# A decoder layer on one core: routing by groups of four tiles, rows scattered to expert-major memory, slots loaded by SyncE

**Profiler page.** How to read it: one execution, slowest core, us unless ns; L and a number is a source line. 1 busy time by engine, 2 the same in 40 slices (tenths; PEclk the granted TensorE clock), 3 DMA queues, 4 the chain that set the end, 5 groups by cost and what they waited for, 6 DMA issues and landing times.

```text
span 278.9 us, 5255 instructions
## 1 busy us (share of the span) xinstructions
PE 229.3 (82%) x1527; PEld 184.3 (66%) x1528; DVE 166.6 (60%) x399; ACT 146.9 (53%) x422; POOL 165.6 (59%) x202
## 2 busy tenths in 40 slices
PE   2799999999999999874003999999999998995750
PEld 2767656777777777653002999898889897882550
DVE  0178799999999999864896553233333332331571
ACT  1144557677667776664262666565556555540041
POOL 0237776776777676452045477777777777762260
PEclk9999999999999999999555799999999999997795
DMA  7999200000000000001000111111111111312822
GB/s 248 311 385 422 92 2 2 9 13 9 19 9 14 9 9 12 19 9 28 1 2 19 39 49 47 51 53 50 54 47 56 48 52 52 52 42 74 257 75 75
DMA packets 16144, 19.65 MB, mean 70 GB/s; under 512 B 2336, under 2 KB 13600, under 8 KB 15872
## 3 DMA queue, kind: packets, MB, share of 16 engines
q1 hardware_dynamic: 13200, 14.07, 14.8%
q0 software_dynamic: 2496, 5.12, 6.8%
q10 hardware_dynamic: 432, 0.28, 0.4%
HBM read 14.80 MB, written 4.65 MB: 70 GB/s over the span
## 4 chain that ended last, share of the span: by engine, by line
PE 46%; POOL 23%; DVE 11%; issue 9%; DMA 6%; ACT 2%; SPq 1%; ACTq 0%; POOLq 0%; DVEq 0%
POOL expert_rows L765 11%; POOL xg L770 11%; PE bank L458 5%; PE bank L440 5%; PE bank L358 5%; PE bank L419 4%; PE bank L433 4%; DMA xg<-x_rows,src_row 2%; PE bank L387 2%; PE bank L539 2%; PE bank L496 2%; DVE rowsel L971 2%; PE bank L514 2%; PE bank L506 2%; DMA early<-expert_rows 2%
## 5 line engine op out<-in xcount | busy, mean ns | idle before, releaser
L1009 DVE TENSOR_TENSOR qu<-kv,bank 128x384 f32<-128x384 f32 x39 | 21.6, 555 | 55.0 <-PE bank L506 54.6
L770 POOL DMA_INDIRECT xg<-x_rows,src_row x39 | 38.9, 997 | 16.3 <-issue 10.7
L765 POOL DMA_INDIRECT expert_rows<-yx,dst_row x39 | 38.5, 986 | 15.5 <-issue 10.7
L664 ACT ACTIVATE early<-wgu_sb 128x768 f32 x39 | 32.9, 843 | 19.4 <-issue 13.1
L731 POOL TENSOR_TENSOR kv<-qk,vn 128x1024 f32<-128x1024 f32 x16 | 31.6, 1973 | 14.6 <-DVE qk L880 14.6
L514 PE MATMUL bank<-wdn_sb,qu 128*128 x234 | 35.7, 289 | 1.0 <-DVE yx L1004 0.6
L496 PE MATMUL bank<-xgT,early 128*128 128x128 f32 x234 | 34.5, 285 | 0.7 <-ACT xgT L672 0.5
L506 PE MATMUL bank<-xgT,early 128*128 128x128 f32 x234 | 33.2, 279 | 0.0
L514 PEld LDWEIGHTS bank<-wdn_sb,qu 128*128 128x128 f32 x234 | 29.1, 191 | 5.2 <-issue 4.1
L668 ACT ACTIVATE kv<-bank 128x384 f32<-128x384 f32 x39 | 19.2, 491 | 24.5 <-PE bank L496 24.5
L496 PEld LDWEIGHTS bank<-xgT,early 128*128 128x128 f32 x234 | 30.2, 198 | 2.6 <-issue 2.6
(11 more groups left out here) (163 smaller groups left out, 470.1 us busy)
## 6 DMA issues: line engine op xcount, KB each, us to landing
wgu_sb<-in_wgu SPq DMA_DIRECT2D x1, 3072.0 KB, 13.9
early<-expert_rows SPq DMA_DIRECT2D x8, 256.0 KB, 4.5
wdn_sb<-in_wdn SPq DMA_DIRECT2D x1, 1536.0 KB, 16.0
x_all<-in_xn SPq DMA_DIRECT2D x4, 256.0 KB, 7.9
x_rows<-x_all SPq DMA_DIRECT2D x16, 64.0 KB, 1.5
out_rows<-early SPq DMA_DIRECT2D x4, 256.0 KB, 2.2
xT_sb<-in_xT SPq DMA_DIRECT2D x3, 256.0 KB, 7.9
xg<-x_rows,src_row POOLq DMA_INDIRECT x39, 2.6
```

Source lines behind the costliest of these rows:

```text
L664: act_f(wb[:, u, :], wgu_sb[:, bass.ds(e * (2 * FP), 2 * FP)], ACT.Copy).then_inc(S["wb_ready"], 1)
L765: g.indirect_dma_start(y_dram, bass.IndirectOffsetOnAxis(ap=dst_row[:, t:t + 1], axis=0), yx[:, t % UNR, :], None).then_inc(y_scattered[t ...
L770: g.indirect_dma_start(xg[:, j % UNR, :], None, x2_dram, bass.IndirectOffsetOnAxis(ap=src_row[:, j:j + 1], axis=0)).then_inc(xg_loaded[j % ...
```

**Old kernel.**

| what | value |
|---|---|
| time, median of three runs | 280.6 us |
| the profiled execution's own time | 280.84 us |
| its span in the profile | 278.9 us |
| PE busy | 229.3 us (82%) |
| VectorE (DVE) busy | 166.6 us (60%) |
| GpSimd (POOL) busy | 165.6 us (59%) |
| ScalarE (ACT) busy | 146.9 us (53%) |

**Reference program.**

```python
x = layernorm(x + linear_attention(x, Wq, Wk, Wv, Wo, bo))    # chunks of 128, running sum of k^T v
x = layernorm(x + cross_attention(x, ctx, ctx, ...))          # softmax over 32 context rows, causal mask
def ffn(x):                                                   # 8 experts, 128 -> 352 -> 128
    probs = softmax(x @ router_w)
    w, idx = top_k(probs, 2); w = w / w.sum()
    return sum_k w[k] * (silu(x @ gate[idx[k]]) * (x @ up[idx[k]])) @ down[idx[k]]
x = layernorm(x + ffn(x))
```

**Patch.** Routing goes by groups of four tiles. For three of the groups it is done inside the attention loop, on VectorE and PE; the group's numbers give each row a place in a memory of eight regions, one per expert, and GpSimd scatters each row of x2 twice to that memory, with the address to which its result has to return. These regions are filled with empty records first. SyncE loads a slot as 128 rows that lie one behind another. Nine slots, full tiles of the first two groups, run before the scatters of the last two groups have to be through. The last loads are split over two queues, and the last half of the final normalization takes its inverse root by Newton steps on VectorE. The old routing (the lines behind the attention loop on all engines) is gone. The core of the diff; the bodies of the slot loops keep their matmuls:

```diff
+NSL1 = 9
+NSL2 = NSLOT - NSL1
+CAP = NTOK
+NXD = E * CAP + P
+REC = D + 2
...
-            for t in range(NT):
-                sp.wait_ge(S["x2_ready"], t + 1)
-                sp.dma_start(x2_dram[t * P:(t + 1) * P, :], x2_all[:, t, :]).then_inc(S["x2_stored"], 16)
+            sp.wait_ge(S["empty_ready"], 1)
+            xd_tiles = xd_rows.rearrange("(n p) c -> p n c", p=P)
+            for lo in range(0, NXD // P, 43):
+                sp.dma_start(xd_tiles[:, lo:lo + 43, :], empty_rec[:].unsqueeze(1).broadcast_to([P, 43, REC])).then_inc(S["filled"], 16)
+
+            for j in range(NSLOT):
+                if j == 0:
+                    sp.wait_ge(S["tb1_ready"], 1)
+                    for b in (0, 1):
+                        sp.wait_ge(dispatched[b], 16 * TOPK * TPB)
+                if j == NSL1:
+                    sp.wait_ge(S["tb2_ready"], 1)
+                    for b in (2, 3):
+                        sp.wait_ge(dispatched[b], 16 * TOPK * TPB)
+                row = sp.value_load(rowi[0:1, j:j + 1], min_val=0, max_val=E * CAP)
+                if j >= UNR:
+                    sp.wait_ge(S["xgt_ps"], j - UNR + 1)
+                    sp.wait_ge(S["dst_ready"], j - UNR + 1)
+                sp.dma_start(xg[:, j % UNR, :], xd_rows[bass.ds(row, P), :]).then_inc(xg_loaded[j % UNR], 16)
...
+            for q in (0, 2):
+                sp.dma_start(yk[:, 4 * q:4 * q + 4], yv[:, 4 * q:4 * q + 4]).then_inc(y_ld[q], 16)
...
+            def rank(b):
+
+                pe.wait_ge(S["hot_ready"], b + 1)
+                wait(pe, S["pos_ready"], b)
+                if b < 2:
+                    pe.wait_ge(S["sblk_ready"], sums(11 + b * TPB))
+                if b == 2:
+                    pe.wait_ge(S["tb1_ready"], 1)
+                if b == 3:
+                    pe.wait_ge(S["qu_ready"], NT)
+                mm(rank_of(b), onesb, cum[:, b % 2, :, 0:TPB + 1].rearrange("p e n -> p n e"), start=True, stop=False)
+                mm(rank_of(b), strictb, hotc[:, b % 2, :, 1:].rearrange("p e n -> p n e"), start=False, stop=True).then_inc(S["rank_ps"], 1)
...
-                    estep(i, u)
-            with pe.Fori(2, NIT) as i:
+                    j = UNR * i + u
+                    if j >= 1:
+                        gate(i, u)
+                    if j != NSL1:
+                        turn(i, u)
+                    if j >= 1:
+                        up(i, u)
+                    if j == 2:
+                        rank(3)
+                        pe.wait_ge(S["tb1_ready"], 1)
+                    if j == NSL1 + 2:
+                        pe.wait_ge(S["tb2_ready"], 1)
+                    if j >= 2:
+                        down(i, u)
+                    if j == NSL1:
...
+            def dispatch(t):
+
+                pool.wait_ge(S["pos_ready"], t // TPB + 1)
+                for k in range(TOPK):
+                    g.indirect_dma_start(xd_dram, bass.IndirectOffsetOnAxis(ap=posi[:, k, t:t + 1], axis=0),
+                                         x2e[:, t, k:k + D + 1], None).then_inc(dispatched[t // TPB], 16)
...
+            def records():
+
+                pool.wait_ge(S["ld_tables"], 16)
+                for k in range(TOPK):
+                    g.tensor_copy(x2e[:, :, k * (D + 1):k * (D + 1) + 1], c32[:, C_TOK + k * NT:C_TOK + (k + 1) * NT].unsqueeze(2)
+                                  ).then_inc(S["tok_ready"], 1)
+                g.memset(empty_rec[:], 0.0).then_inc(S["empty_ready"], 1)
...
+                if 17 <= s < 25:
+                    dispatch(s - 17)
+
+            for t in range(NT // 2, NT):
+                dispatch(t)
+
+            for j in range(NSLOT):
+                pool.wait_ge(S["dst_ready"], j + 1)
+                pool.wait_ge(S["y_ready"], j + 1)
+                g.indirect_dma_start(y_dram, bass.IndirectOffsetOnAxis(ap=dst_row[:, j:j + 1], axis=0),
...
+            def first_choice(b):
+
+                t = slice(b * TPB, (b + 1) * TPB)
+                if b == 0:
+                    dv.wait_ge(S["ld_tables"], 16)
+                    v.memset(hotc[:, :, :, TPB + 1], 0.0)
+                dv.wait_ge(S["logits_ready"], (b + 1) * TPB)
+                then(v.tensor_reduce(top[:, 0, t], logits[:, t], AX.X, ALU.max))
+                then(TT(eq[:], logits[:, t], lane(top[:, 0, t]), ALU.is_equal))
+                then(TT(cand[:], eq[:], rev, ALU.mult))
+                then(v.tensor_reduce(pick[:], cand[:], AX.X, ALU.max))
+                then(TT(onehot[:, 0], rev, lane(pick[:]), ALU.is_equal))
+                then(STT(l2nd[:], onehot[:, 0], -3e38, logits[:, t], ALU.mult, ALU.add))
+
+            def second_choice(b):
+
...
+                then(TT(eq[:], l2nd[:], lane(top[:, 1, t]), ALU.is_equal))
+                then(TT(cand[:], eq[:], rev, ALU.mult))
+                then(v.tensor_reduce(pick[:], cand[:], AX.X, ALU.max))
+                then(TT(onehot[:, 1], rev, lane(pick[:]), ALU.is_equal))
...
+                wait(dv, S["rank_ps"], b - 1)
+                carry = c32[:, C_BASE:C_BASE + E] if b == 0 else cum[:, (b + 1) % 2, :, TPB]
+                v.tensor_copy(hotc[:, b % 2, :, 0], carry)
+                then(TT(hotc[:, b % 2, :, 1:TPB + 1].rearrange("p e n -> p n e"), onehot[:, 0], onehot[:, 1], ALU.add))
+                v.tensor_tensor_scan(cum[:, b % 2].rearrange("p e n -> p (e n)"), c32[:, C_FIRST:C_FIRST + E * (TPB + 2)],
+                                     hotc[:, b % 2].rearrange("p e n -> p (e n)"), 0.0, ALU.mult, ALU.add).then_inc(S["hot_ready"], 1)
+
+            def positions(b):
...
+                dv.wait_ge(S["rank_ps"], b + 1)
+                flat = lambda t: t.rearrange("p k n e -> p k (n e)")
...
+                with nc.allow_low_precision(reason="one nonzero term, a whole number"):
+                    then(v.tensor_reduce(posi[:, :, b * TPB:(b + 1) * TPB], posk[:], AX.X, ALU.add))
+                last = posi[:, 1, b * TPB:(b + 1) * TPB]
+                TS(last, last, 1.0, None, ALU.add).then_inc(S["pos_ready"], 1)
+
+            ones_e = c32[:, C_ONES:C_ONES + E]
+            iota = c32[:, C_IOTA:C_IOTA + NSL2]
...
+                v.tensor_reduce(texp[:, 0:n], past[:, 0:n], AX.X, ALU.add)
+                then(TT(hops[:, 0:n], past[:, 0:n], slots(step, n), ALU.mult))
+                v.tensor_reduce(rowb[:, 0:n], hops[:, 0:n], AX.X, ALU.add)
+                then(TS(texpi[:, lo:lo + n], texp[:, 0:n], float(E - 1), None, ALU.min))
+
+            def full_tiles():
...
+                then(TS(cnti[:], rank_of(1)[:, TPB], 0.0, None, ALU.add))
+                then(TS(cnti[:], cnti[:], P.bit_length() - 1, None, ALU.logical_shift_right))
+                then(TT(tiles_of[:], cnti[:], c32[:, C_BASE:C_BASE + E], ALU.subtract))
+                v.tensor_tensor_scan(tiles_to[:], ones_e, tiles_of[:], 0.0, ALU.mult, ALU.add)
+                then(TS(step_of[:], tiles_of[:], -float(P), float(CAP), ALU.mult, ALU.add))
+                slot_experts(NSL1, 0, tiles_to[:], step_of[:])
+                STT(rowi[:, 0:NSL1], iota[:, 0:NSL1], float(P), rowb[:, 0:NSL1], ALU.mult, ALU.add).then_inc(S["tb1_ready"], 1)
+
+                then(TT(left[:], tiles_of[:], tiles_to[:], ALU.subtract))
+                then(TS(left[:], left[:], float(NSL1), None, ALU.add))
...
+                then(STT(used[:, 0:E], left[:], 0.0, tiles_of[:], ALU.max, ALU.min))
...
+
+            def rest_counts():
+
+                then(TS(cnti[:], rank_of(3)[:, TPB], float(P - 1), None, ALU.add))
+                then(TS(cnti[:], cnti[:], P.bit_length() - 1, None, ALU.logical_shift_right))
+                then(TT(tiles_of[:], cnti[:], base2[:], ALU.subtract))
+                v.tensor_tensor_scan(tiles_to[:], ones_e, tiles_of[:], 0.0, ALU.mult, ALU.add)
+                then(STT(step_of[:], tiles_of[:], -float(P), step2[:], ALU.mult, ALU.add))
...
+            def rest_tiles():
+
+                slot_experts(NSL2, NSL1, tiles_to[:], step_of[:])
+                then(STT(rowb[:], iota, float(P), rowb[:], ALU.mult, ALU.add))
+                TS(rowi[:, NSL1:NSLOT], rowb[:], left[:, 0:1], float(E * CAP), ALU.add, ALU.min).then_inc(S["tb2_ready"], 1)
...
+                if s == 18:
+                    positions(0)
...
+                if s in (16, 20, 24):
+                    first_choice((s - 16) // TPB)
+                if s in (17, 21, 25):
+                    second_choice((s - 17) // TPB)
...
+                if s in (22, 26):
+                    positions((s - 18) // TPB)
+                if s == 23:
+                    full_tiles()
...
+            def destination(j):
+
+                dv.wait_ge(xg_loaded[j % UNR], 16 * (j // UNR + 1))
+                STT(dst_row[:, j:j + 1], xg[:, j % UNR, 0:1], xg[:, j % UNR, D + 1:D + 2], c32[:, C_SPARE + j:C_SPARE + j + 1], ALU.add, ALU.max
+                    ).then_inc(S["dst_ready"], 1)
...
+            first_choice(3)
+            second_choice(3)
```

(235 more changed lines are left out.)

219 lines of the change are left out of this document (70 added, 149 removed).

**After the run.** Run time went down by 3.6%.

The changed kernel takes 269.97 us (median of four runs, 268.6 to 271.25) against 280.71 us before in the same comparison: a ratio of 0.9638, 95% interval 0.9557 to 0.9719.

The account below looks back on a forecast made before the run. The prediction took a serial stretch without expert work, then GpSimd's queue of two indirect DMAs per slot, as the bound. Its terms, -19 - 8 + 10 + 3, gave -14 us; it took 12.6 off for 268 us, range 261 to 277.

Parts of the forecast that it names:

- main step: Slot loop: loads by SyncE instead of GpSimd let it go at PE's pace, 38 steps at 0.2 us, gain 8.
- the term for the attention loop: Attention loop: added routing and first slot table are 14 us of VectorE work, 10 of it on the path.
- slot 9: Slot loop: after the remaining 16 scatters, 20 us, with landing and loading, this slot comes some 3 us late.
- the end: The kernel's end: stays as it is, within 1 us.
- 22 us without expert work: Between last router logits and first slot's transpose: PE does no expert work; early routing gains 19 us.
- The 3 us left for safety: Stretch between attention loop and slots: 3 of its 22 us were assumed to remain, for a gain of 19.
- the 1.4 us taken off the sum: Whole kernel: 12.6 us taken off instead of the summed 14, for waits that can't be seen.
- The way to a slower kernel: Attention loop and slots: scatters cost 20 us more, unhidden loads 0.2 us per slot; about 288 us, slower 0.06.

**Why the prediction was right, and where its sum was wrong.**

The forecast was 268 us with a range of 261 to 277; 269.97 us was measured. Its main step, the slots' gathers taken out of GpSimd's queue, was right; the term for the attention loop was half of what it cost, and two small terms, slot 9 and the end, came out lower than forecast.

The main cause of the measured 10.7 us is that the slots' gathers left GpSimd's queue, where an indirect DMA costs about 1 us and 0.3 us of issue and had to alternate with the scatter of results. That queue was full: 56 such DMAs in 70 us, which at 1.26 us each fill 70.6. Of the 10.0 us between the two profiles 8.4 lie in the slots' steps and 2.5 behind them; the attention loop's loss of 20.2 and the 19.2 gained behind it nearly cancel. With SyncE loading the slots (consecutive rows, nothing else changed) the kernel of before took 264.2 us, a ratio of 0.9405 (0.9297 to 0.9512), and its 38 slot steps 83.5 us in place of 95.6. With the gathers put back on GpSimd the changed kernel took 300.6 us, its steps 2.61 us from slot 12 on in place of 2.21; in the kernel before the same steps took 2.58. The Trainium skill's "DMA: Bandwidth & Descriptors", section "SWDGE vs HWDGE vs iDMA", says that GpSimd's cores compute the descriptors of a DMA issued there, and that those of SyncE are made by hardware; the trace agrees in that GpSimd is busy 0.96 to 1.00 us on average for each of its indirect DMAs.

Point by point:

- "The loop goes at PE's pace, 38 steps at 0.2 us, a gain of 8": measured 8.4 us (95.6 to 87.1). PE's own pace is better than the 2.30 us read from one early pair of transposes: 2.12 us in a fed step, and with SyncE's loads alone the gain is 12.1 us. The changed kernel loses part of that in its first five steps, which take 2.4 to 3.6 us at a low granted clock (0.77 from 152 to 166 us) and between routing of the last group on VectorE. From slot 12 on it gains 9.6 us, before that it loses 1.2. So the mechanism was right, and that the sum came out at 8 was luck in part.
- "22 us without expert work, of which 19 are gained": the stretch went from 19.6 to 0.4 us, 19.2 gained. The 22 was misread. The chain's logits row at 129.72 us is that of the tile before the last, at which routing of the first 15 tiles began; the last logits came at 132.09 us. The 3 us left for safety covered the misreading.
- "14 us of VectorE work in the attention loop, 10 on the path, since the loop's drain has gaps" (the drain are its last tiles, when no new tile enters): this is the step that failed. The loop's end moved by 20.2 us, from 132.1 to 152.3. With the scatters of two groups taken out of the loop it came at 146.9 (in one run), with the routing out as well at 132.05: VectorE's routing costs 14.9 us, the scatters up to 5.3, which the sum had at nothing. (2.0 of the 5.3 are a late start of the first tile, long before any scatter; its cause is open.) Half of the 14.9, 7.4 us, is lost by the twelfth of the 16 tiles (its logits at 126.56 in place of 119.15 us), most of the time with VectorE full: there its work has no gap to go to, and the forecast, which read 18.95 of 20 us busy, said so. The gaps in the drain could not be used either. There the loop is a chain from engine to engine, and the thirteenth tile, behind the first slot table, loses 5.9 us more: PE waited 5.2 us for the operation that stood behind the table. PE's granted clock was 0.66 from 130 to 140 us and 0.50 from 144.8 to 149.6, in place of 1.00 with routing behind the loop (124 to 128 us), so that the drain's matmuls took longer too (a group of eight took 2.07 us at 146.5 us, 1.16 at the same place with routing behind the loop). Up to 4.3 of the 14.9 us are small VectorE operations that waited for GpSimd, as the last section shows; no run takes these waits, the work and the clock apart.
- "Slot 9 comes 3 us late": it came in time. The scatters of the last groups left GpSimd at 170.6 us, and PE waited for no load at slot 9. The step into it took 3.45 us and the one out of it 1.43, because the program transposes this slot behind its step's products; together that is 0.6 us more than two fed steps. The same pair took 3.48 and 1.43 with all routing behind the loop.
- "The end stays as it is, within 1 us": from the last transpose on the profile shows 29.1 us in place of 31.6. What did that is open. The new end took 29.1 us in three profiles, but the old one 31.6 and, with SyncE's loads alone, 27.1. In part that is the clock: PE's was 0.72 from 262 to 268 us in the slower of the old two, and 1.00 from 248 to 255 us in the faster. No run tried the new end by itself.

Against the forecast sum of -14 us (-19 - 8 + 10 + 3) the profiles show -10 us (-19.2 - 8.4 + 20.2 - 2.5; slot 9's 0.6 us is inside the -8.4). The loop was 10 us worse; slot 9 and the end, which the sum had at +3 together, made 5.5 of it good, and the 1.4 us taken off the sum brought 268 nearer. That 268 and 270 agree so well is partly chance. The way to a slower kernel that the forecast named, scatters that hold the loop back by 20 us more and 0.2 us a slot lost, did not come: the loop lost 10 us more than forecast, at most 5.3 of it by the scatters, and the slots gained.

Early routing by itself is no gain over the kernel before: +20.2 and -19.2 us cancel. It pays only for what the change needs. With all routing and scatters behind the loop the changed kernel took 277.6 us, since 16 scatters in a row (19 us from the first to the last) then stand ahead of the first slot.

**What to carry to other kernels.**

When one queue alternates two costly DMAs per step, take one of them to another queue first and time that alone, even with other rows: it tells in a few lines what that step alone can give, here 264 us, and so what the rest of a redesign may cost. Work moved from a serial stretch into a pipeline is free only where an engine idles and nobody waits for its next operation. Here neither held: in the full loop the engine was full, and in the drain each operation waited for the one before it, so that idle time there was latency, not room. And in a chain of waits, check which tile a row belongs to before calling it the last.

**What the runs showed of the hardware.**

VectorE operations of a few elements took up to ten times their time beside GpSimd. In the timeline of the changed kernel the same operation stands twice, first beside GpSimd's 128x512 operation and then not:

```profile
78.89 1.05 POOL L796 TENSOR_TENSOR pn<-pr,rsm 128x512 f32<-128x512 f32 x1
79.10 0.88 DVE L910 TENSOR_TENSOR eq<-logits,top 128x32 f32<-128x32 f32 x1
...
108.25 0.19 DVE L910 TENSOR_TENSOR eq<-logits,top 128x32 f32<-128x32 f32 x1
```

It ended 0.04 us after GpSimd's (79.98 and 79.94). The longest waits begin during a scatter that is followed by that operation:

```profile
130.13 0.97 POOL L777 DMA_INDIRECT dispatched_rows<-x2e,posi  x1 [0.30 <-issue]
130.65 1.58 DVE L952 TENSOR_SCALAR texpi<-texp 128x9 int32<-128x9 f32 x1
131.12 1.06 POOL L796 TENSOR_TENSOR pn<-pr,rsm 128x512 f32<-128x512 f32 x1
```

A COPY of 128x8 elements at 142.23 us took 1.74 us in the same way. Both ended 0.05 us after the operation behind the scatter (132.23 and 132.18, 143.97 and 143.92). With the scatters behind the loop the same two took 0.16 and 0.18 us:

```profile
128.00 0.16 DVE L948 TENSOR_SCALAR texpi<-texp 128x9 int32<-128x9 f32 x1
```

But the scatters are not the whole of it. In that kernel six small operations of the loop's routing still took 0.88 to 0.92 us in place of 0.19 beside GpSimd's 128x512 operation, 4.3 us in all; in the changed kernel three did, which with the two long ones makes 5.1 us. So the waits differ by 0.8 us between the two kernels and explain little of what the scatters cost the loop; they come with routing inside the loop. Not every operation waits: reductions, and those that read a matmul's bank, ran beside GpSimd at their usual length (0.17 us for a reduction at 78.90 us, 0.23 for an addition from a bank at 95.96). With all routing behind the loop, and no 128x512 operation beside it, none waited. The Trainium skill's "SBUF — State Buffer", section "Who interferes with whom", says that VectorE, in some modes or with two inputs in SBUF, and GpSimd take a shared port pair as a lock, and the later one waits. The trace agrees in the wait; which mode the copy and the TENSOR_SCALAR ran in no row shows, and no run took the lock away by itself.
